# Routed experts on 23 blocks of gathered rows instead of masked dense tiles, in a gated attention and mixture-of-experts layer

## The chip, the cores and the metric

One core of a Trainium2 chip runs the whole kernel as one program with five instruction streams: TensorE (PE), VectorE (DVE), ScalarE (ACT), GpSimd (POOL) and SyncE (SP), which issues the plain DMAs. The streams are ordered among each other by semaphores only. The metric is the device time of one execution in microseconds (us); the profile's times are counted from the first instruction of its span.

## The reference

The input x has 4 sequences of 256 tokens with 256 features. The reference adds to it a gated attention part (fp8-rounded projections, self attention and cross attention over 64 context rows, 8 groups of two heads), and then a gated feed-forward part. Only the second is touched by the change. For T = 1024 tokens, E = 8 experts of width F = 176 and a shared expert of width 352:

```python
xf = layernorm(x).reshape(T, 256)
scores = sigmoid(xf @ w_router)                     # T x 8
top_vals, top_idx = top_k(scores, 2)
top_vals = top_vals / sum(top_vals)
combine[t, top_idx] = top_vals                      # zero for the six other experts
for e in range(8):
    he = silu(xf @ w1[e]) * (xf @ w3[e])            # w1, w3: 256 x 176
    out += combine[:, e:e+1] * (he @ w2[e])         # w2: 176 x 256
shared = silu(xf @ ws1) * (xf @ ws3) @ ws2          # ws1, ws3: 256 x 352
x = x + tanh(g_ffn) * (out + shared)
```

## The kernel before, in words

Each matrix product that needs fp32 accuracy is made of three 16-bit products: both operands are split in a head (fp16) and a tail (bf16, the rest), and head x head, head x tail and tail x head are summed in PSUM (`split3`). Heads are written by ACT, tails by DVE. The helper `mm` (line 278 of the profile) issues every matmul, `copy` (line 626) every plain copy or scaling on ACT.

Attention runs over 32 items (4 sequences x 8 groups), software-pipelined over PE, ACT, DVE and POOL. In the last two items, which have nothing more to project, the first feed-forward work begins: layer statistics of the first 6 token tiles (`MID` = 6 of 8 tiles of 128 tokens), their normalised rows (`moe_input`, into `stage`), their transposes, and the first weight tiles.

Feed-forward, before: the 8 experts and the shared one are laid side by side as one hidden layer of 8 x 176 + 352 = 1760 columns, cut in FT = 14 tiles of 128. Every token goes through every tile. It is done in two halves of 512 tokens, so 28 steps. In one step `up` makes the two hidden products (12 matmuls of 512 columns), `spread` multiplies the transposed combine weights `combT` with a selection matrix, so that each hidden row gets the weight of its expert for each token (1 matmul of 512), ACT makes the silu, DVE two products (`hidden`: `hmid`, `hfull`), ACT the head and DVE the tail of it, and two steps later `down` adds the tile's share of the output (12 matmuls of 256 columns) in PSUM banks 6 and 7. After the 14 tiles of a half `sums_out` adds the sums, times the gate, to `x_sb`.

Routing: `logits` on PE, sigmoid on ACT, then on DVE `route_first` and `route_second`, chains of small operations (each waits for the one before through `step`) that find the best and second-best expert of each token; the last four make the combine weights, which `routing_transposes` turns. The routing of tokens 512 to 1023 is done in the course of the steps of the first half.

Weights come through a ring of 4 slots: SP loads a tile of 768 columns, ACT writes its head to `whi` (`weight_heads`) and DVE its tail to `wlo` (`weight_tails`), and the slot is free for the load of the tile 4 later. Before, tiles 3 to 13 are split one by one in the steps of the first half; PE waits in each step for its own tile. In the profile this is line 1139 on DVE.

POOL has nothing to do in the feed-forward part but the two powers that give the reciprocal deviations (lines 1359 and 1362). SP's queue holds the weight loads and the two output stores (line 270), each after the `sums_out` of its half.

## Time and profile before

| | |
|---|---|
| median of 3 runs | 591.34 us (589.56 to 591.37) |
| the profiled execution | 590.99 us |
| its span, first to last instruction | 589.2 us |
| mean granted TensorE clock | 0.973 of full |
| PE busy | 538.5 us, 91% |
| DVE busy | 459.5 us, 78% |
| ACT busy | 379.1 us, 64% |
| POOL busy | 248.6 us, 42% |

Busy time is the union of an engine's instructions. A row of a timeline starts with start and duration in us; in square brackets stands how long the engine was idle before it and what released it. A row of a group ends with total busy time and the mean of one instruction in ns. A matmul's duration contains the time it takes through the array, and the next one starts while it is under way, so starts, not durations, show its cost in a row of many. The granted clock is a share of 2.4 GHz.

### The profile page before, as it was taken

Reading aid. Unit: us, or ns where it says so; the run is one execution under the profiler, and the core shown is the slowest. Engines: PE = TensorE matmul, PEld = TensorE weight load, DVE = VectorE, ACT = ScalarE, POOL = GpSimd, SP = SyncE. Lnnn points to the kernel's source line nnn. Section 1 sums busy time; section 2 is a strip of 40 time slices with the busy share of each in tenths; the row PEclk is TensorE's granted clock in tenths of the full one; section 3 lists DMA queues with packets and bytes.
Section 4 is the critical chain, followed back from the end, with each engine's and each line's share of the span. In section 5 each row is a group of like instructions: output and inputs, shape, how many; then the busy total and the mean of one; then the engine's idle time right before and its main releaser. Section 6 shows DMA issues by size and latency. Waiting matters only on the chain.

```text
span 589.2 us, 12726 instructions
## 1 busy us (share of the span) xinstructions
PE 538.5 (91%) x4500; PEld 412.4 (70%) x4500; DVE 459.5 (78%) x956; ACT 379.1 (64%) x1009; POOL 248.6 (42%) x300
## 2 busy tenths in 40 slices
PE   3978548999999999999999999999977999999996
PEld 3857536778888888888888888888855455555554
DVE  5967787788898888888888888888887786665543
ACT  1538766778778778878878878878856554532231
POOL 1111037556766756766766766766762000000000
PEclk9989787999999999999999999999988999999999
DMA  7635833000000000000000000000012030001001
GB/s 252 210 88 148 244 128 90 28 22 2 1 2 1 2 2 2 2 2 2 2 2 2 1 2 2 1 2 2 2 46 63 27 108 27 1 2 37 0 0 36
DMA packets 10412, 23.44 MB, mean 40 GB/s; under 512 B 2049, under 2 KB 4577, under 8 KB 10354
## 3 DMA queue, kind: packets, MB, share of 16 engines
q1 hardware_dynamic: 10354, 22.69, 12.8%
q8 instruction: 34, 0.56, 0.4%
q14 instruction: 24, 0.20, 0.1%
HBM read 19.54 MB, written 1.05 MB: 35 GB/s over the span
## 4 chain that ended last, share of the span: by engine, by line
PE 80%; DVE 9%; ACT 3%; SPq 2%; issue 2%; DMA 2%; POOL 2%; DVEq 0%; ACTq 0%
PE ps L278 66%; PE ps L379 6%; PE ps L430 4%; PE ps L436 2%; DMA ring<-in_wall 2%; DVE wlo L930 1%; POOL rstd L1303 1%; SPq L246 1%; SPq L245 1%; DVE bn L883 1%; DVE plo L1144 1%; POOL late L1324 1%; ACT late L626 1%; DVE negmax L1039 1%; DVE var L1006 0%
## 5 line engine op out<-in xcount | busy, mean ns | idle before, releaser
L1318 POOL TENSOR_SCALAR late<-late,rinv 128x256 f32<-128x256 f32 x128 | 69.7, 557 | 85.2 <-DVE rinv L1047 85.2
L278 PE MATMUL ps<-whi,xq 128*128 128x128 f16 (+1 forms) x512 | 92.2, 247 | 1.8 <-DVE wlo L930 1.1
L278 PE MATMUL ps<-wlo,xq 128*128 128x128 bf16 (+1 forms) x512 | 89.0, 247 | 0.0
L1309 POOL TENSOR_TENSOR qklo<-q,late 128x512 bf16<-128x512 f32 x64 | 74.2, 1159 | 21.0 <-DVE late L1027 21.0
L723 ACT ACTIVATE late<-ps,negmax 128x256 f32<-128x256 f32 x128 | 59.6, 470 | 34.0 <-DVE negmax L1039 34.0
L626 ACT ACTIVATE q<-ps,aff 128x512 f32<-128x512 f32 (+2 forms) x98 | 71.4, 729 | 9.2 <-PE ps L379 5.0
L1303 POOL TENSOR_TENSOR rstd<-var,mhalf 128x10 f32<-128x10 f32 x32 | 64.2, 2006 | 27.5 <-DVE var L1010 27.5
L278 PE MATMUL ps<-late,vuse 128*128 128x256 f32 x256 | 71.9, 410 | 0.2 <-ACT late L626 0.2
L278 PE MATMUL ps<-xq,whi 128*128 128x512 f16 x224 | 66.6, 379 | 0.9 <-DVE late L1243 0.7
L379 PE MATMUL ps<-cst,xn 128*128 128x128 f32 x320 | 53.5, 284 | 11.0 <-DVE xn L1018 5.1
L278 PE MATMUL ps<-phi,catq 128*128 128x256 f16 x256 | 57.6, 273 | 1.7 <-DVE catq L1081 1.7
L278 PEld LDWEIGHTS ps<-late,vuse 128*128 128x128 f32 x256 | 46.9, 202 | 16.1 <-ACT late L626 11.3
L278 PE MATMUL ps<-plo,catq 128*128 128x256 bf16 x256 | 57.6, 273 | 0.0
L278 PEld LDWEIGHTS ps<-whi,xq 128*128 128x128 f16 x512 | 50.4, 98 | 6.1 <-issue 1.7
L278 PEld LDWEIGHTS ps<-wlo,xq 128*128 128x128 f16 x512 | 50.4, 98 | 3.8
L1006 DVE TENSOR_REDUCE var<-sq 128x10 f32<-128x1280 f32 x32 | 47.5, 1485 | 6.7 <-ACT sq L700 6.6
L626 ACT ACTIVATE late<-late 128x512 f16<-128x512 f32 x28 | 17.6, 630 | 53.2 <-PE ps L278 43.9
L626 ACT ACTIVATE late<-ps,sm 128x256 bf16<-128x256 f32 x64 | 26.9, 471 | 35.1 <-PE ps L278 35.1
L278 PE MATMUL ps<-cst,ring 128*128 128x128 f32 x256 | 34.7, 301 | 15.2 <-DMA ring<-in_wall 15.2
L626 ACT ACTIVATE late<-ps 128x512 f32<-128x512 f32 (+1 forms) x72 | 43.3, 603 | 7.4 <-PE ps L278 6.7
L1039 DVE TENSOR_REDUCE negmax<-ps 128x2 f32<-128x512 f32 x64 | 43.4, 680 | 2.5 <-PE ps L278 2.5
L278 PEld LDWEIGHTS ps<-cst,ring 128*128 128x128 f32 x256 | 34.1, 216 | 16.0 <-issue 9.3
(161 smaller groups left out, 1351.0 us busy)
## 6 DMA issues: line engine op xcount, KB each, us to landing
ring<-in_wall SPq DMA_DIRECT2D x16, 512.0 KB, 4.2
ring<-in_ffn SPq DMA_DIRECT2D x13, 384.0 KB, 3.2
ring<-in_wp SPq DMA_DIRECT2D x8, 512.0 KB, 4.3
x_sb<-in_x SPq DMA_DIRECT2D x1, 1024.0 KB, 6.1
vxhi<-phi SPq DMA_DIRECT2D x8, 128.0 KB, 2.3
vxlo<-plo SPq DMA_DIRECT2D x8, 128.0 KB, 2.4
out<-x_sb SPq DMA_DIRECT2D x2, 512.0 KB, 2.9
ring<-in_t SPq DMA_DIRECT2D x3, 96.0 KB, 2.1
```

The source lines that it names most:

```text
L245: sp.dma_start(vxhi[to, b * G * D:(b + 1) * G * D], vshi[rows, b // 2, :]).then_inc(s["ld_vx"], 16)
L278: return nc.tensor.matmul(o, lhsT, rhs, start=start, stop=stop, **k)
L379: last = nc.tensor.transpose(bank(bk, P, h * S + t * P), xn[:, par, blk * D:(blk + 1) * D], ident)
L430: last = nc.tensor.transpose(bank(3 + h, P, tc * S + t * P), prob[:, (2 * h + t) * S + tc * P:(2 * h + t) * S + (tc + 1) * P], ident)
L436: last = nc.tensor.transpose(bank(6, P, h * P), probx[:, 2 * h * SC:(2 * h + 2) * SC], ident)
L626: return nc.scalar.activation(o, i, ACT.Identity, **k)
L723: last = nc.scalar.activation(prob[:, n * S:(n + 1) * S], bank(3 + h, S, (n % 2) * S), ACT.Exp, bias=negmax[:, n:n + 1], accum_out=rsum[:, ...
L1006: V.tensor_reduce(var[:, :], flat_sq[:, :].rearrange("p (g d) -> p g d", d=D), AX, ALU.add).then_inc(s["red_done"], 1)
L1039: V.tensor_reduce(negmax[:, 2 * h:2 * h + 2], bank(3 + h).rearrange("p (t s) -> p t s", t=2), AX, ALU.max, negate=True).then_inc(s["max_do ...
L1303: PL.tensor_tensor(rstd[:, :], var[:, :], mhalf[:, :], ALU.pow).then_inc(s["pow_done"], 1)
L1309: PL.tensor_tensor(qklo[:, cols], q32[:, cols], qk[:, cols], ALU.subtract).then_inc(s["qlo_done"], 1)
L1318: last = PL.tensor_scalar(prob[:, cols], prob[:, cols], rinv[:, n:n + 1], 1.0, ALU.mult, ALU.mult)
```

## The change

Instead of all tokens through all experts, each token goes only through its two.

- Routing yields positions. The one-hot choices of a tile (`chosen`) are multiplied on PE with triangular and all-ones matrices (`ranks`), which counts for each token how many before it chose the same expert; `positions` adds the expert's region (1024 rows each) and writes the row numbers of both choices. The two parts are now 6 tiles and 2 tiles, not 4 and 4.
- POOL writes the normalised rows (256 values, the token's number and its first position) by 16 indirect DMAs of 128 rows, one for each tile and choice, to a buffer `rows` in HBM (`send_rows`). SP has filled this buffer once before, right after the attention's weight loads.
- `block_map` computes on DVE, from the counts of each expert, which expert each of 23 blocks of 128 rows belongs to, where its weights lie (`weight_at`) and which rows to fetch; rows past an expert's count get a number out of bounds, and are skipped by the DMA. PE loads the 23 weight offsets into registers.
- Each block: POOL gathers 128 rows (`fetch_rows`), PE transposes them, ACT and DVE split them, PE makes both hidden products at once (6 matmuls of 352 columns), ACT and DVE the silu and product, PE transposes, ACT and DVE split, PE makes the output (6 matmuls of 256 columns), ACT copies it out, and POOL scatters it to a buffer `sums` in HBM (`send_sums`), row 2t or 2t+1 for the token t. There are 4 row buffers, 4 output buffers, and pairs of the others.
- After the blocks SP loads `sums` back in four parts into the ring, and DVE adds both rows of each token times their weights (`expert_sums`).
- The shared expert is 3 tiles for each half of the tokens. The first half's steps stand in the routing stage, the second half's behind the blocks.
- All weights (12 chunks of 1024 columns through the same ring) are split before the first block; POOL makes the tails of chunks 2, 3 and 5.
- `spread`, `routing_transposes`, the combine weights and the loops over the steps are gone.

The core of the diff, with the new functions:

```diff
+BLOCKS = 23
+ROOM = B * S
...
+            sp.dma_start(rows_hbm.rearrange("(p n) d -> p n d", p=P), cst[:, 0:ROW].unsqueeze(1).to_broadcast([P, E * ROOM // P, ROW])).then_inc(s["rows_set"], 16)
...
+                    tails_done(sp, q - RING)
...
+            for n in range(4):
+                sp.wait_ge(st_y[n], 16 * len(range(n, BLOCKS, 4)))
+            sp.wait_ge(s["f_hi"], CHUNKS)
+            tails_done(sp, CHUNKS - 1)
+            y_rows = sums_hbm.rearrange("(n p k) d -> p n (k d)", p=P, k=2)
+            for n in range(4):
+                sp.dma_start(y_in[n], y_rows[:, 2 * n:2 * n + 2, :]).then_inc(ld_y[n], 16)
+            for n in range(4):
+                sp.wait_ge(s["f_add"], 4 * n + 4)
+                sp.dma_start(out.rearrange("(n p) d -> p n d", p=P)[:, 2 * n:2 * n + 2, :],
+                             x_sb[:, :].rearrange("p (n d) -> p n d", n=NT)[:, 2 * n:2 * n + 2, :]).then_inc(s["st_out"], 16)
...
+            logits(0, 0, MID)
             up(0, 0, 0)
             out_project(ITEMS - 1)
             up(0, 1, 1)
+            input_transposes(MID, NT, 5)
+            ranks(0, 0, MID)
+            logits(1, MID, NT)
+            pe.wait_ge(s["acc_done"], ITEMS)
+            down(0, 0, 0)
+            up(0, 2, 0)
+            down(0, 1, 1)
+            ranks(1, MID, NT)
+            down(0, 2, 0)
+            pe.wait_ge(s["f_map"], 2)
+            at_reg = [pe.value_load(weight_at[0:1, b:b + 1], min_val=EBASE, max_val=EBASE + (E - 1) * EW) for b in range(BLOCKS)]
+            pe.wait_ge(s["f_hi"], CHUNKS)
+            tails_done(pe, CHUNKS - 1)
+            pe.wait_ge(s["blocks_set"], 1)
+            pe.wait_ge(s["f_sum"], 2)
...
+            def block_transposes(b):
+                pe.wait_ge(ld_row[b % 4], 16 * (b // 4 + 1))
+                wait(pe, "g_xlo", b - 1)
+                for c in range(C):
+                    last = nc.tensor.transpose(bank(b % 2, P, c * P), xg[b % 4][:, c * P:(c + 1) * P], ident)
+                last.then_inc(s["g_xT"], 1)
...
+            def block_up(b):
+                pe.wait_ge(s["g_xlo"], b + 1)
+                wait(pe, "g_h", b - 1)
+                for c in range(C):
+                    wc = bass.ds(at_reg[b] + c * 2 * F, 2 * F)
+                    last = split3(bank(2 + b % 2, 2 * F), xhi[b % 2][:, c * P:(c + 1) * P], xlo[b % 2][:, c * P:(c + 1) * P], whi[:, wc], wlo[:, wc], c == 0, c == C - 1)
+                last.then_inc(s["g_up"], 1)
...
+            def block_down(b):
+                pe.wait_ge(s["g_hlo"], b + 1)
+                wait(pe, "g_y", b - 1)
+                for c in range(2):
+                    wc = bass.ds(at_reg[b] + 4 * F + c * H, H)
+                    last = split3(bank(6 + b % 2, H), hThi[b % 2][:, c * P:(c + 1) * P], hTlo[b % 2][:, c * P:(c + 1) * P], whi[:, wc], wlo[:, wc], c == 0, c == 1)
+                last.then_inc(s["g_dn"], 1)
+            block_transposes(0)
+            block_transposes(1)
+            for b in range(BLOCKS + 2):
+                if b < BLOCKS:
+                    block_up(b)
+                if 1 <= b <= BLOCKS:
+                    hidden_transposes(b - 1)
+                if b >= 2:
+                    block_down(b - 2)
+                if b + 2 < BLOCKS:
+                    block_transposes(b + 2)
+            pe.wait_ge(s["g_y"], BLOCKS)
+            up(1, 0, 1)
+            up(1, 1, 0)
+            down(1, 0, 1)
+            up(1, 2, 1)
+            down(1, 1, 0)
+            down(1, 2, 1)
...
+            weight_heads(3)
+            scores_out(0, 0, MID)
+            weight_heads(4)
             silu_out(0, 0)
             silu_out(1, 1)
+            input_heads(1)
+            hidden_heads(0, 0)
+            weight_heads(5)
+            scores_out(1, MID, NT)
+            hidden_heads(1, 1)
+            silu_out(2, 0)
+            weight_heads(6)
+            hidden_heads(2, 0)
+            for q in range(7, CHUNKS):
+                weight_heads(q)
...
+            def block_out(b):
+                act.wait_ge(s["g_dn"], b + 1)
+                if b >= 4:
+                    act.wait_ge(st_y[b % 4], 16 * (b // 4))
+                copy(yb[b % 4], bank(6 + b % 2, H)).then_inc(s["g_y"], 1)
+            block_heads(0)
+            block_heads(1)
+            for b in range(BLOCKS + 2):
+                if b < BLOCKS:
+                    block_silu(b)
+                if 1 <= b <= BLOCKS:
+                    block_hidden_heads(b - 1)
+                if b >= 2:
+                    block_out(b - 2)
+                if b + 2 < BLOCKS:
+                    block_heads(b + 2)
+            silu_out(3, 1)
+            silu_out(4, 0)
+            hidden_heads(3, 1)
+            hidden_heads(4, 0)
+            silu_out(5, 1)
+            hidden_heads(5, 1)
...
+            def positions(part, t):
+                n = t.stop - t.start
+                dve.wait_ge(s["f_rank"], part + 1)
+                here = ps[:, 4, 64:64 + NT * E].rearrange("p (n e) -> p n e", n=NT)[:, t, :]
+                step(V.tensor_tensor(r_a[:, t, :], here, region.unsqueeze(1).to_broadcast([P, n, E]), ALU.add))
+                step(V.tensor_tensor(r_at[:, :, t, :], r_o[:, :, t, :], r_a[:, t, :].unsqueeze(1).to_broadcast([P, 2, n, E]), ALU.mult))
+                step(V.tensor_reduce(r_pos[:, :, t], r_at[:, :, t, :], AX, ALU.add))
+                V.tensor_copy(xrow[:, t, H + 1:H + 2], r_pos[:, 0, t].unsqueeze(2))
+                step(V.tensor_copy(row_to[:, :, t], r_pos[:, :, t]))
+                dve.sem_inc(s["f_pos"], 1)
...
+            route_first(0, early)
...
+            hidden(0, 0)
+            dve.wait_ge(s["f_rs"], 2)
+            moe_input(MID, NT)
+            route_second(0, early)
+            input_tails(1)
+            positions(0, early)
+            hidden_tails(0, 0)
+            hidden(1, 1)
+            route_first(1, late_)
+            route_second(1, late_)
+            hidden_tails(1, 1)
+            hidden(2, 0)
+            positions(1, late_)
+            block_map()
+            hidden_tails(2, 0)
...
+            def block_rows(b):
+                dve.wait_ge(ld_row[b % 4], 16 * (b // 4 + 1))
+                step(V.scalar_tensor_tensor(half_to[:, b:b + 1], xg[b % 4][:, H + 1:H + 2], row_id[:, b:b + 1], xg[b % 4][:, H:H + 1], ALU.not_equal, ALU.add))
+                V.tensor_tensor(y_to[:, b:b + 1], half_to[:, b:b + 1], row_far[:, b:b + 1], ALU.add).then_inc(s["g_to"], 1)
...
+            for q in range(4, CHUNKS):
+                if q not in GPSIMD_TAILS:
+                    weight_tails(q)
+            sums_out(0)
...
+            block_tails(0)
+            block_tails(1)
+            for b in range(BLOCKS + 2):
+                if b < BLOCKS:
+                    block_rows(b)
+                    block_hidden(b)
+                if 1 <= b <= BLOCKS:
+                    block_hidden_tails(b - 1)
+                if b + 2 < BLOCKS:
+                    block_tails(b + 2)
+            hidden(3, 1)
...
+            def expert_sums(q):
+                dve.wait_ge(ld_y[q], 16)
                 for k in range(2):
+                    if k:
+                        dve.wait_ge(s["f_add"], 4 * q + 2)
+                    else:
+                        dve.wait_ge(s["f_sum"], 2 if q < 2 else 4)
+                    for n in range(2):
+                        v = x_sb[:, (2 * q + n) * H:(2 * q + n + 1) * H]
+                        ins = V.scalar_tensor_tensor(v, y_in[q][:, n, k * H:(k + 1) * H], gates[:, k, 2 * q + n:2 * q + n + 1], v, ALU.mult, ALU.add)
+                        ins.then_inc(s["f_add"], 1)
+            expert_sums(0)
+            expert_sums(1)
             sums_out(1)
+            expert_sums(2)
+            expert_sums(3)
...
+            def send_rows(first, end):
+                for n in range(first, end):
+                    for k in range(2):
+                        PL.indirect_dma_start(rows_hbm[:, :], bass.IndirectOffsetOnAxis(ap=row_to[:, k, n:n + 1], axis=0), xrow[:, n, :], None).then_inc(s["rows_out"], 16)
+            def fetch_rows(b):
+                if b >= 4:
+                    pool.wait_ge(s["g_xT"], b - 3)
+                    pool.wait_ge(s["g_to"], b - 3)
+                PL.indirect_dma_start(xg[b % 4][:, :], None, rows_hbm[:, :], bass.IndirectOffsetOnAxis(ap=row_from[:, b:b + 1], axis=0),
+                                      bounds_check=E * ROOM - 1, oob_is_err=False).then_inc(ld_row[b % 4], 16)
+            def send_sums(b):
+                pool.wait_ge(s["g_to"], b + 1)
+                pool.wait_ge(s["g_y"], b + 1)
+                PL.indirect_dma_start(sums_hbm[:, :], bass.IndirectOffsetOnAxis(ap=y_to[:, b:b + 1], axis=0), yb[b % 4][:, :], None,
+                                      bounds_check=2 * B * S - 1, oob_is_err=False).then_inc(st_y[b % 4], 16)
             item(ITEMS - 1, 1, project_next=False, transpose_next=False)
+            weight_tails(2)
+            weight_tails(3)
             pool.wait_ge(s["f_ve"], 2)
             PL.tensor_tensor(rs8[:, MID:NT], ve[:, MID:NT], mhalf[:, MID:NT], ALU.pow).then_inc(s["f_rs"], 1)
+            pool.wait_ge(s["acc_done"], ITEMS)
+            PL.memset(phi_flat[:, 0:at[0]], 0.0).then_inc(s["blocks_set"], 1)
+            weight_tails(5)
+            pool.wait_ge(s["f_pos"], 1)
+            pool.wait_ge(s["rows_set"], 16)
+            send_rows(0, MID)
+            pool.wait_ge(s["f_pos"], 2)
+            send_rows(MID, NT)
+            pool.wait_ge(s["f_map"], 1)
+            pool.wait_ge(s["blocks_set"], 1)
+            pool.wait_ge(s["rows_out"], 16 * 2 * NT)
+            for b in range(4):
+                fetch_rows(b)
+            for b in range(BLOCKS):
+                if b + 4 < BLOCKS:
+                    fetch_rows(b + 4)
+                send_sums(b)
```

## Rows read from the trace of the kernel before

**Rows 1.** Page: span; busy us (share) xinstructions of each engine
```profile
span 589.2 us, 12726 instructions
...
PE 538.5 (91%) x4500; PEld 412.4 (70%) x4500; DVE 459.5 (78%) x956; ACT 379.1 (64%) x1009; POOL 248.6 (42%) x300
```

**Rows 2.** Stretches: length, busy us (xinstructions) by engine, PE clock, DMA share, GB/s
```profile
466.30:584.40 118.10, 117.50 (x710) 64.99 (x710) 70.91 (x116) 44.30 (x70) 0.00 (x0) 1.00 0.09 25
60.00:120.00 60.00, 41.23 (x330) 34.18 (x330) 45.89 (x81) 39.08 (x83) 24.30 (x23) 0.83 0.38 117
```

**Rows 3.** Chain of waits, order of time: start, us, what
```profile
520.82 60.65 PE ps L278 x350
```

**Rows 4.** Timeline of TensorE, 446 to 462 us
```profile
446.18 0.28 PE L278 MATMUL ps<-phi,catq 128*128 128x256 f16 x1 [1.65 <-DVE catq L1081]
...
447.83 0.27 PE L278 MATMUL ps<-plo,catq 128*128 128x256 bf16 x1
447.94 1.04 PE L430 MATMUL ps<-cst,late 128*128 128x128 f32 x8
...
461.23 0.59 PE L278 MATMUL ps<-xq,whi 128*128 128x512 f16 x2
...
461.88 0.59 PE L278 MATMUL ps<-xq,whi 128*128 128x512 f16 x2
```

**Rows 5.** Timeline of VectorE, 448 to 464 us
```profile
448.61 0.94 DVE L1139 TENSOR_TENSOR wlo<-ring,whi 128x768 bf16<-128x768 f32 x1
...
461.38 0.19 DVE L1225 TENSOR_TENSOR q<-q 128x32 f32<-128x32 f32 x1
461.61 0.18 DVE L1226 CAST q<-q 128x32 f16<-128x32 f32 x1
```

**Rows 6.** Timeline of GpSimd, 438 to 465 us
```profile
438.35 1.15 POOL L1309 TENSOR_TENSOR qklo<-q,late 128x512 bf16<-128x512 f32 x1 [0.36 <-DVE late L1027]
...
440.00 0.73 POOL L1357 MEMSET whi<- 128x768 f16 x1
...
463.97 0.71 POOL L1362 TENSOR_TENSOR rs<-ve,mhalf 128x2 f32<-128x2 f32 x1 [12.83 <-DVE ve L889]
```

**Rows 7.** Groups by shape, whole span: busy us, mean ns, idle before
```profile
L1303 POOL TENSOR_TENSOR rstd<-var,mhalf 128x10 f32<-128x10 f32 x32 | 64.2, 2006 | 27.5 <-DVE var L1010 27.5
...
L1063 DVE SCALAR_TENSOR_TENSOR x_sb<-ps,pscale,x_sb 128x512 f32<-128x512 f32 x32 | 23.9, 747 | 0.0
...
L1056 DVE TENSOR_TENSOR pxTlo<-ps,pxThi 128x256 bf16<-128x256 f32 x32 | 13.6, 424 | 1.6 <-ACT pxThi L626 1.3
...
L626 ACT ACTIVATE pxThi<-ps 128x256 f16<-128x256 f32 x32 | 12.8, 401 | 4.4 <-PE ps L436 4.4
...
L1144 DVE TENSOR_TENSOR plo<-ring,phi 128x1024 bf16<-128x1024 f32 x8 | 9.7, 1217 | 2.9 <-ACT phi L626 2.9
...
L626 ACT ACTIVATE phi<-ring 128x1024 f16<-128x1024 f32 x8 | 8.0, 1053 | 0.0
```

**Rows 8.** DMA: GB/s in 40 slices; issues: xcount, KB each, us to landing
```profile
GB/s 252 210 88 148 244 128 90 28 22 2 1 2 1 2 2 2 2 2 2 2 2 2 1 2 2 1 2 2 2 46 63 27 108 27 1 2 37 0 0 36
...
ring<-in_wall SPq DMA_DIRECT2D x16, 512.0 KB, 4.2
...
vxhi<-phi SPq DMA_DIRECT2D x8, 128.0 KB, 2.3
```

**Rows 9.** Instructions of line 278 in 520 to 581 us: duration ns min/median/max
```profile
L278 PEldq FUSED_REGOPS  x60: 46/46/74, 535.5 to 576.5; - x60
```

**Rows 10.** Instructions of line 270, the output store in SP's queue
```profile
L270 SPq DMA_DIRECT2D out<-x_sb x2: 395/396/398, 532.4 to 585.9; - x2
```

**Rows 11.** Line 1035 on VectorE: duration ns min/median/max, first and last start
```profile
L1035 DVE TENSOR_TENSOR qklo<-q,late x32: 424/426/1277, 87.8 to 438.5; 128x256 bf16<-128x256 f32 x32
```

**Rows 12.** Timeline of the end
```profile
584.42 1.41 DVE L1262 SCALAR_TENSOR_TENSOR x_sb<-ps,gate,x_sb 128x512 f32<-128x512 f32 x2 [1.58 <-PE ps L278]
585.86 0.40 SPq L270 DMA_DIRECT2D out<-x_sb  x1
```

545 lines of the change are left out of this document (275 added, 270 removed).

## The prediction, made before the changed kernel was run

> **What bounds the kernel now.** I read the totals first [rows 1]: TensorE is busy for 91% of a span of 589.2 us. The profiled execution took 591.0 us, so 1.8 us lie around its span; the median of the runs shown is 591.3. Then the stretches [rows 2]: from 466.3 to 584.4 us, the feed-forward part, PE is busy for 117.5 of 118.1 us at a clock of 1.00, DVE for 70.9 and ACT for 44.3, POOL not at all. The chain of waits agrees [rows 3]: it stays on the matmuls of the helper line 278 in one piece of 60.65 us. So this stretch is bound by matmul columns and by little else. It holds 28 steps (14 hidden tiles of each half of the tokens), thus 118.1/28 = 4.22 us each. Their columns explain it: three 512-column matmuls start within 0.65 us, 0.217 each, and fifteen 256-column ones within 1.65 us, 0.11 each [rows 4]; a step has 12 of the first (up), one more (spread) and 12 of the second (down), 13 x 0.217 + 12 x 0.11 = 4.1.
>
> **What the change takes away.** Of the 28 steps, 6 stay (the shared expert, 3 tiles a half) without spread: 12 x 0.217 + 12 x 0.11 = 3.9 us each. The blocks add, per block: up with 6 matmuls of 352 columns (0.217 x 352/512 = 0.149, so 0.9), 4 transposes of 128 columns (eight take 1.04 us [rows 4], so 0.55), down with 6 x 0.11 = 0.7; 2.15 us. PE's work falls from 118 to 6 x 3.9 + 23 x 2.15 = 73 us. If PE stayed the bound, 45 us would go. The question is what is late next, and there are three stages.
>
> **Stage 1, up to the first block.** Where routing starts little moves: the last item loses a DVE weight tail of 0.94 us and the partial tile [rows 5], and gains four transposes and longer chunks; I take 0, within 1 either way. The rstd of the last two token tiles is ready at 463.97 + 0.71 = 464.7 [rows 6], as before. From there DVE works in order:
> moe_input of two tiles 0.8; route_second(0) of 9 dependent small steps, which start 0.23 apart [rows 5], 2.1 with its copy; input_tails 0.7; positions(0) 1.1; hidden_tails(0) and hidden(1) 1.4; then logits(1), the sigmoid and route_first(1) 1.6; route_second(1) 1.7; hidden_tails(1) 0.7; hidden(2) 0.7 and PE's down(1) and ranks(1) 1.2; positions(1) 1.1; block_map, whose 8 small steps give 1.9 and whose 184- and 552-element ones about 3.3, 5.2; hidden_tails(2) 0.7. That sums to 19.0, so DVE is at 483.7 us where before it was deep in the steps. Only then come the weight tails of chunks 4 and 6 to 11. Tail 4 (1.22 for 1024 columns [rows 7]) frees the slot for chunk 8 at 484.9. A 512 KB load lands 4.2 us after issue, and at 252 GB/s [rows 8] the next ones follow 2.1 us apart: chunk 11, the short one, is there at 494.9. Its head and tail (1.05 and 1.22 for a whole chunk [rows 7], less here) end at 496.7. sums_out(0) is 2 x 0.75 [rows 7], so PE passes its wait for f_sum at 498.2. The gates' four small steps lie beside the first transposes.
> Beside that, two queues may be later. PE stands from 485.1 (down(2) ended) at 23 loads of a register. No row has one: PE's register operations take 0.05 us [rows 9] at the low end; at the high end I take a small DMA's 2.3 us [rows 8], the nearest thing that fetches from memory. Up to 0.57 us each they are hidden, and I take that they are, as the nearer row is the register operation's. POOL starts its 16 scatters after a memset of 3944 words (768 fp16 took 0.73 [rows 6], so 4 to 7 us from 464.7) and the tail of chunk 5 (twice 1.15 [rows 6]), thus at 472.
>
> **The price of an indirect transfer on POOL** has no row. From below: SP's queue is held 0.40 us by a plain DMA [rows 10]. From above: POOL's power takes 2.0 us for ten elements a lane [rows 7], loop work of the kind that 128 row addresses would need. I take c = 1.15, between them and the row of a 512-column POOL operation [rows 6]. A landing takes 2.3 us from issue for 128 KB [rows 8]; of that I keep 1.9 behind c. Then the scatters end at 472 + 16 x 1.15 = 490.4, land at 492.3, and the first gather is there at 495.4, hidden under 498.2.
> The port: DVE's L1035 has a median of 426 ns and one of 1277, at 438.5 [rows 11], just while POOL's L1309 ran (438.35 to 439.50 [rows 6]); it waited for POOL. DVE's weight tails read two SBUF tiles too, and meet 16 scatters. If each of six tails waits for one, that is 6 x 1.15 = 7 us; if an indirect transfer doesn't hold the port, 0. I take 2. Stage 1 ends at about 500 us.
> That is what the Trainium skill says in SBUF — State Buffer, Who interferes with whom: a DVE instruction with two SBUF inputs contends with a GpSimd instruction that reads SBUF, and the pair is locked for the whole instruction. By that rule, and if the descriptor work reads all the while, the 7 us would stand and the sum be 5 us longer; the trace shows it for a tensor operation only.
>
> **Stage 2, the blocks.** Four row buffers are gathered ahead, but POOL's order is fetch(b+4), send(b), fetch(b+5), and send(b) waits for y(b). So the gather of block b+5 is issued only when block b is finished. PE's order puts transposes(b+5) at the end of its step b+3, and down(b+2), in step b+4, stands behind them. That closes a loop over two blocks: copy-out of y on ACT (a 256-column copy out of PSUM 0.40 [rows 7], hops and drain 0.3), send c, fetch c, landing 1.9, then on PE transposes 0.3, up 0.9, transposes 0.3, down 0.7. Sum: 0.7 + 2.3 + 1.9 + 2.2 = 7.1, with hops on POOL 7.2. PE is then busy for 60% of the time, in bursts; in the stretch 60 to 120 us, where it is busy 69%, the granted clock is 0.83 [rows 2]. That adds up to 0.45 to PE's part; I take 0.3: 7.5 us for two blocks, 3.75 a block. The floors are lower: PE 2.15, ACT three copies of 0.40 and a silu near it, 1.6; DVE two of 0.42 [rows 7], a product and two tiny steps, 1.6 (up to 2 more if each meets POOL). So POOL's round trip sets the pace, not an engine's work. The first two blocks are out at 8.4; block 19 after nine more rounds, 67.5; the last three have their rows already and go at 2.5, 7.5. That is 83.4, with the last copy 84: 584 us.
>
> **Stage 3, behind the blocks.** PE waits for the last y, then does up, up, down, up: 3 x 2.6 + 1.3 = 9.1. The last tile's product, head and tail are 0.7 + 0.6 + 0.7 with hops, 2.3; its down lies beside what follows. So DVE is free at 595.4. The loads of y have landed by then (last send at 585, landed 587, first load at 591, second 593). expert_sums are four chunks of four 256-column operations, each half of 747 ns and the fixed part, 0.43 [rows 7], so 1.75 a chunk: two, 3.5; sums_out(1) 1.5; two more, 3.5: 603.9. From DVE's last end before to the end of the span it was 589.2 - 585.83 = 3.4 [rows 1, 12], and the store is half as long now: 3.2. Span 607, execution 1.8 more: 609 us, 3% slower. The shared half here is no cover for the blocks; it covers the last scatter and the loads.
>
> **Rivals.** *The round trip is short* (faster or level). If POOL takes 0.4 or less for a transfer, as SP does, the loop is 0.7 + 0.8 + 1.9 + 2.2 = 5.6 and less, the clock stays up, and the pace falls toward the engines' 2.4. At 5.6 a block costs 2.8 and the end is 498 + 66 + 23 + 2 = 589 us; at the floor, 498 + 6 + 22 x 2.4 + 25 = 582. It decides from a round of 5.8 us, 2.9 a block: below that the change is faster. For it: the work really falls by 45 us. Against it: four things in a row, and 35 us of serial routing and 23 of tail. I give 586 for it.
> The Trainium skill has a rule for this, DMA: Bandwidth & Descriptors, Anatomy of one DMA: about 2.0 us plus bytes over 436 GB/s a transfer, mostly the write's receipt, with the descriptors small. As an estimate of that page, 2.3 for 132 KB and little for c, the round would be 5.4 and the time 588 us.
> *POOL is dear.* If c is 2.0, as the power, the round is 9.2, scatters end at 504, the first block starts near 509, and the sum is 609 + 9 + 9 x 1.7 = 633 us. For it: an address for each of 128 rows.
> *The clock halves or PE loads are dear.* At 1.2 GHz in the blocks, PE's 2.2 become 4.4 and the round 9.4: 609 + 9 x 1.9 + 3 = 629. Register loads of 1.2 us each move the first block to 513: 622. I give 625 for the pair.
>
> **How the numbers follow.** About 0.3% is what can be told from no change here. My forecast (600 to 618, at 609) gets 0.45; the short round trip 0.20, of which 0.15 faster and 0.05 level; dear POOL 0.18; clock or loads 0.17. Faster 0.15, same 0.05, slower 0.80. The range goes from 588, the loop at SP's price, to 634, the dear POOL's; it leaves out the engines' floor and a sum of both dear cases.
>
> **What would show it.** In the changed profile: POOL's transfers at 1.15 us and y copies in pairs 7.5 us apart; ACT's and DVE's first block operations near 500 us; the waits of PE's row transposes ending on a DMA; a granted clock near 0.85 in the blocks; last DVE sum near 604. It is wrong if blocks follow each other at about 2.5 us with PE waiting for ACT or DVE, if the row transposes never wait, or if the first block starts after 510.

## The result, and the profile after

The changed kernel takes 619.23 us (median of 4, 615.77 to 623.57) against 591.36 us for the kernel before beside it: a ratio of 1.048, 95% interval 1.041 to 1.056, slower by 4.8%. The profiled execution took 617.94 us, its span is 616.1 us.

From the page of the changed kernel (busy us and share of the span by engine; the span in 40 slices; the chain that ended last by engine):

```profile
span 616.1 us, 12650 instructions
...
PE 500.7 (81%) x4312; PEld 401.6 (65%) x4317; DVE 460.2 (75%) x1038; ACT 384.0 (62%) x1052; POOL 320.6 (52%) x364
...
PE   4977658899999999999999999999684417555683
...
POOL 1111045576676666766767667666536733555530
PEclk9989778999999999999999999999896757999897
...
PE 65%; DVE 11%; DMA 7%; POOL 6%; issue 5%; ACT 3%; SPq 2%; POOLq 0%; DVEq 0%; ACTq 0%
```

Against [rows 1] PE has 38 us less work (500.7 for 538.5), and the span is 27 us longer. The last 12 slices show where: PE is at 6, 8, 4, 4, 1, 7, 5, 5, 5, 6, 8, 3, where before it was full to the end [rows 2]. The granted clock falls with it. The chain, which before stayed on PE's matmuls [rows 3], has 7% of DMA and 6% of POOL.

Three times of the trace cut the new part in its stages: PE's first row transposes start at 505.57 (I had about 500), ACT's last copy of a y starts at 592.36 (584), the span ends at 616.1 (607). So stage 1 was 5.6 us late, the blocks took 86.8 us instead of 84, the rest 23.7 instead of 23. That is 9.1 of the 10.2 us between 609 and the median; the rest is that the median lies 1.3 us above the profiled execution, and rounding.

**Stage 1.** Timeline of PE of the changed kernel (start us, us, engine, line; in brackets the idle time before and its releaser):

```profile
489.63 0.40 PE L329 MATMUL ps<-whi,late 128*128 128x256 f16 x1 [7.29 <-DVE late L1357]
...
491.95 0.42 PE L329 MATMUL ps<-whi,late 128*128 128x256 f16 x1
505.57 1.09 PE L649 MATMUL ps<-cst,phi 128*128 128x128 f32 x4 [13.20 <-issue]
```

and the line that loads the weight offsets (duration in ns min/median/max, first and last start):

```profile
L638 PEldq TENSOR_LOAD <-xn x23: 294/301/706, 489.7 to 504.6; - x23
L638 PEldq FUSED_REGOPS  x23: 146/146/165, 490.3 to 505.0; - x23
L638 PEldq SEQ_ASSERT  x23: 18/18/24, 490.5 to 505.2; - x23
```

PE's 13.2 us of idleness ahead of the first block are put down to "issue": it waited for nobody, its own queue worked through 23 register loads, one every 0.68 us (22 steps in the 14.9 us between the first and the last start), each a load of 0.30, a register operation of 0.15 and gaps. They stand behind PE's last output product of the shared half, which waited for DVE's last hidden tail (488.88 + 0.69 = 489.57), and behind the block map, whose last step ended at 488.7.

Timeline of DVE of the same kernel:

```profile
463.82 3.77 DVE L1222 TENSOR_SCALAR stage<-x_sb,mv,rs 128x256 f32<-128x256 f32 x2 [0.22 <-POOL rs L1562]
...
471.15 1.94 DVE L1319 COPY stage<-xn 128x6 f32<-128x6 f32 x1
...
481.53 0.69 DVE L1352 TENSOR_TENSOR late<-ps,xq 128x512 f32<-128x512 f32 x1 [3.77 <-ACT xq L904]
...
488.88 0.69 DVE L1357 TENSOR_TENSOR late<-late 128x512 bf16<-128x512 f32 x1
...
502.58 1.40 DVE L1409 SCALAR_TENSOR_TENSOR x_sb<-ps,gate,x_sb 128x512 f32<-128x512 f32 x2
```

and of POOL:

```profile
463.74 3.38 POOL L1564 MEMSET phi<- 128x3944 f32 x1
470.94 2.12 POOL L1535 TENSOR_TENSOR wlo<-ring,whi 128x1024 bf16<-128x1024 f32 x1 [3.81 <-ACT whi L701]
...
490.75 1.96 POOL L1541 DMA_INDIRECT rows<-stage,xn  x1 [0.30 <-issue]
...
494.29 0.96 POOL L1541 DMA_INDIRECT rows<-stage,xn  x1 [0.31 <-issue]
501.55 1.17 POOL L1548 DMA_INDIRECT phi<-rows,xn  x1 [6.30 <-DMA rows<-stage,xn]
```

More was late by then. DVE's two normalisations, 0.74 us where nothing runs beside them, took 3.77, side by side with POOL's memset of 3.38; a copy of 6 words a lane took 1.94, side by side with POOL's tail of chunk 5 (470.94). Then DVE stood for 3.77 us ahead of 481.53, waiting for ACT's silu and so for PE, whose 24 matmuls of down and up ahead of that silu (from 474.15 to about 480.7) ran for the most part at a granted clock of 0.50, that is 1.2 GHz (the stretch; the clock is the third figure from the end):

```profile
474.10:479.20 5.10, 4.83 (x17) 2.64 (x19) 3.25 (x15) 0.63 (x1) 3.89 (x4) 0.50 0.23 81
```

By the prediction's own prices they take 3.9 us; they took 6.6. One scatter (490.75) took 1.96 instead of 0.96, beside DVE's weight tails. And the last scatter, issued at 494.3, landed 6.3 us after its issue had ended, beside the last weight loads, so that the first gather started only at 501.6.

**The blocks.** The chain of waits of the changed kernel, one round of two blocks (start us, us, what):

```profile
547.46 0.44 PE ps L649 x2
547.90 0.89 PE ps L329 x6
548.79 0.22 PE ps L666 x2
549.01 0.67 PE ps L329 x6
...
549.70 0.39 ACT phi L701
...
550.21 0.53 issue
...
550.95 1.02 POOL sums L1555
...
552.28 2.81 DMA phi<-rows,xn
...
555.13 0.44 PE ps L649 x2
```

PE's row transposes start at 547.46 and again at 555.13: 7.67 us for two blocks. Between them lie four matmul groups on PE (2.2), the copy of y on ACT, POOL's send (1.02 and 0.31 until the next), and the gather, 2.85 from its issue to PE's start. This is the loop of the prediction, row for row.

### The profile page after: what moved, and what is told of

Same layout as the page of the kernel before. It is cut to its first block, busy times and chain, and to the rows that moved or that the text cites. A ratio compares the mean times of both kernels' runs of the same rounds, so it can differ in the third digit from the quotient of the medians.

```text
span 616.1 us, 12650 instructions
## 1 busy us (share of the span) xinstructions
PE 500.7 (81%) x4312; PEld 401.6 (65%) x4317; DVE 460.2 (75%) x1038; ACT 384.0 (62%) x1052; POOL 320.6 (52%) x364
## 4 chain that ended last, share of the span: by engine, by line
PE 65%; DVE 11%; DMA 7%; POOL 6%; issue 5%; ACT 3%; SPq 2%; POOLq 0%; DVEq 0%; ACTq 0%
PE ps L329 51%; PE ps L430 6%; DMA phi<-rows,xn 5%; PE ps L481 4%; POOL rows L1541 3%; PE ps L487 2%; DMA ring<-in_wall 2%; POOL sums L1555 1%; ACT phi L701 1%; DMA rows<-stage,xn 1%; DVE stage L1222 1%; DVE x_sb L1447 1%; PE ps L649 1%; DVE bn L978 1%; DVE wlo L1025 1%
## 5 line engine op out<-in xcount | busy, mean ns | idle before, releaser
L701 ACT ACTIVATE phi<-ps 128x256 f16<-128x256 f32 (+2 forms) x71 | 28.3, 402 | 44.1 <-PE ps L649 35.6
L329 PE MATMUL ps<-whi,phi 128*128 x184 | 47.0, 314 | 0.9 <-DVE phi L1386 0.7
L329 PE MATMUL ps<-cst,ring 128*128 128x128 f32 x256 | 35.3, 304 | 14.9 <-DMA ring<-in_wall 14.9
L649 PE MATMUL ps<-cst,phi 128*128 128x128 f32 x46 | 11.0, 331 | 42.8 <-DMA phi<-rows,xn 29.7
```

What stands on the lines that cost most here:

```text
L329: return nc.tensor.matmul(o, lhsT, rhs, start=start, stop=stop, **k)
L649: last = nc.tensor.transpose(bank(b % 2, P, c * P), xg[b % 4][:, c * P:(c + 1) * P], ident)
L701: return nc.scalar.activation(o, i, ACT.Identity, **k)
```

## The experiments

Each was compared with the kernel before on the same chip, whose median was 590.1 to 591.4 us; where two changed kernels ran on different chips, their ratios compare better than their medians. T0 below is the start of the first row transposes, Y the start of the last copy of a y, the tail the time from Y to the end of the span; they are those of one profiled execution each. Some runs test one term of the sum, some add up what was learned.

One thing has to be known for reading T0. The code up to the routing is the same in all of these kernels, and yet DVE's normalised rows of the last two tiles start at 463.82 in the changed kernel and anywhere from 461.42 to 464.67 in the others. So T0 alone moves by up to 3 us without an edit; stage 1 proper is T0 less that start, 41.75 us in the changed kernel.

**Sends one block late.** POOL gathers block b + 4 and then sends y(b - 1) instead of y(b), so a gather no longer stands behind the end of a block.

```diff
                 if b + 4 < BLOCKS:
                     fetch_rows(b + 4)
-                send_sums(b)
+                if b >= 1:
+                    send_sums(b - 1)
+            send_sums(BLOCKS - 1)
```

> The changed kernel with one edit in POOL's order: the scatter of block b-1, not b, stands behind the gather of block b+4. Buffers, engines and work are the same. Theory (POOL's order closes a round trip): y copies came 7.66 us apart for two blocks; now the same round spans three blocks, 2.6 a block, and POOL's own 1.33 + 1.33 = 2.66 becomes the bound. The blocks fall from 87 us to about 65, the time from 619 to 597. Rival 1 (the landing of a gather, 2.8 us, or the four row buffers set the pace): order changes nothing, within 2 us of 619. Rival 2 (PE at the low clock sets the pace): at most 3 us gained, pace above 3.5.

Measured: 593.06 us (589.83 to 595.25), ratio 1.003 (1.001 to 1.005). T0 505.2, Y 567.7: the blocks took 62.5 us instead of 86.8, and everything else stayed. POOL's timeline of this kernel:

```profile
522.04 1.02 POOL L1555 DMA_INDIRECT sums<-phi,xn  x1 [0.30 <-issue]
523.37 1.02 POOL L1548 DMA_INDIRECT phi<-rows,xn  x1 [0.31 <-issue]
524.70 1.02 POOL L1555 DMA_INDIRECT sums<-phi,xn  x1 [0.30 <-issue]
...
533.18 1.03 POOL L1555 DMA_INDIRECT sums<-phi,xn  x1 [0.82 <-ACT phi L701]
```

Its transfers follow each other every 1.33 us, 2.66 us a block, with a wait for a y copy (the last row) here and there. So the order of two calls in POOL's queue cost 24 us of blocks, and by the medians 26 of the 28 us that the change lost. It also shows what comes next: not PE's 2.15, but POOL's two transfers.

**The last tails earlier.** Tails 4, 6 and 7 move ahead of the shared expert's third tile on DVE, head 7 ahead of a silu on ACT; slots come free sooner, and the weight loads no longer meet the last scatter.

```diff
             hidden_tails(1, 1)
+            weight_tails(4)
+            weight_tails(6)
+            weight_tails(7)
             hidden(2, 0)
             positions(1, late_)
```

> The changed kernel with the weight tails of chunks 4, 6 and 7 on DVE, and the heads of 6 and 7 on ACT, moved to where both stand idle (DVE 477.8 to 481.5), ahead of positions(1) and block_map. Theory (the late weight loads collide with the last row scatters, whose landing took up to 7.9 us instead of 2.9, and end stage 1): loads of chunks 8 to 11 are over before the last scatter, which lands at 498; the first row transposes go from 505.6 to about 502, time 615 to 616. Rival (POOL's chain of 16 scatters, 20 us, bounds stage 1 by itself): less than 1 us, as the chain isn't shorter.

Measured: 619.56 us (619.08 to 621.95), ratio 1.050. The first gather was issued at 498.63 instead of 501.55, T0 was 503.53, 2.0 us sooner, and put down to "issue" again: the register loads. But the normalised rows had started 1.4 us sooner too (462.39), so stage 1 proper was only 0.6 us shorter (41.14). The last scatter did land sooner, 2.7 us after its issue had ended instead of 6.3, as the theory says; the 615 to 616 us it forecast missed, as the loads held PE. Y was 593.88, 1.5 us later, so the blocks took 90.4 us. What made them longer is settled by the experiment with added matmuls below.

**Register loads in the blocks.** Three offsets are loaded ahead, then one in each step.

```diff
-            at_reg = [pe.value_load(...) for b in range(BLOCKS)]
+            for b in range(3):
+                load_offset()
...
                 if b >= 2:
                     block_down(b - 2)
+                load_offset()
```

> The changed kernel with PE's 23 register loads spread: three ahead of the blocks, one more in each block's step, behind its down and ahead of the next row transposes. Theory (stage 1 ends with these loads: 23 of them from 489.7 to 505.2, 0.66 each, and the transposes at 505.6): the wait then ends with sums_out(0) at 504.0, so the first transposes come 1 to 1.5 us earlier, and no more, as the weight tails stand right behind. In the blocks the loads fall into the wait for the gather. Time 617.5. Rival (loads cost PE's queue in each block, as it has its own 0.66 to do before the transposes): 23 x 0.66 = 15 us slower in the worst case.

Measured: 619.43 us (618.01 to 621.98), ratio 1.050. PE's timeline of this kernel:

```profile
504.09 0.66 PE L657 MATMUL ps<-cst,phi 128*128 128x128 f32 x2 [11.85 <-DMA phi<-rows,xn]
```

"issue" has become a wait for the first gather, and the start moved by 1.5 us only (stage 1 proper 40.38, so 1.4), as the gather stood close behind. Y was 595.1, the blocks 91.0 us. That is no price of the loads in the blocks: x_early, which has none there, took 90.4, both at a granted clock of 0.84 in the blocks. The loads were the last of three things, not the only one.

**Both.**

> Both edits, the early weight tails and the spread register loads. Each alone is stopped by the other (and the gathers, first one issued at 498.6 in x_early, landed near 501.5): theory, together the first row transposes come at 501.6 instead of 505.6, and the time is 615, if the clock in the blocks stays that of the changed kernel; x_early had 2 us less before the blocks, and lost them in the blocks at a mean clock of 0.75. Rival (stage 1 doesn't end with the loads): 619 again.

Measured: 618.17 us (614.34 to 620.13), ratio 1.049. T0 500.52, 5 us sooner; but the normalised rows had started 2.4 us sooner (461.42), so the two together bring 2.6 us of stage 1 (39.10), a little more than the 0.6 and 1.4 of each alone. Y is 588.8, and in the median of the runs 1 us is left, which the intervals (1.046 to 1.051 against 1.041 to 1.056) do not tell from nothing; the forecast of 615 missed.

**Memset later.** POOL's memset waits for DVE's normalised rows (`f_x1`).

```diff
             pool.wait_ge(s["acc_done"], ITEMS)
+            pool.wait_ge(s["f_x1"], NT)
             PL.memset(phi_flat[:, 0:at[0]], 0.0)
```

> The changed kernel with POOL's memset of 3944 columns held until moe_input's last tile is written (one wait more on POOL). Theory (POOL and DVE shut each other out: two moe_input operations took 3.77 us instead of 0.8 while the memset ran 3.38): moe_input is back at 0.8, everything to the first scatter comes 3 us earlier, and the time falls by 2 to 3 us, to 616.5. Rival (moe_input was long for another reason, the power's late result): 0, or a loss, as POOL's tail of chunk 5 comes later.

Measured: 616.76 us (614.56 to 617.92), ratio 1.043 (against 1.048, whose interval reaches down to 1.041); T0 503.82, and as the normalised rows started only at 464.67, stage 1 proper took 39.15 us, 2.6 less: as much as both edits before together, and what was forecast. DVE's timeline of this kernel

```profile
464.67 0.74 DVE L1222 TENSOR_SCALAR stage<-x_sb,mv,rs 128x256 f32<-128x256 f32 x2 [0.22 <-POOL rs L1562]
465.32 0.20 DVE L1303 SCALAR_TENSOR_TENSOR xn<-xn 128x48 f32<-128x48 f32 x1
...
467.27 1.66 DVE L1308 CAST xn<-xn 128x8 f16<-128x8 f32 x1
468.97 2.05 DVE L1309 COPY stage<-place 128x6 f32<-128x6 f32 x1
```

beside POOL's

```profile
465.52 3.38 POOL L1565 MEMSET phi<- 128x3944 f32 x1 [0.89 <-DVE stage L1222]
468.87 2.12 POOL L1535 TENSOR_TENSOR wlo<-ring,whi 128x1024 bf16<-128x1024 f32 x1
```

show what happened: the normalisation is at 0.74 again, and the lock has moved to a cast of 8 words (1.66 us, until the memset ends) and a copy of 6 words (2.05, until POOL's tail ends; both take 0.17 in the changed kernel, where the memset is over before them). The scalar_tensor_tensor of 465.32, like the tensor_tensor and tensor_reduce rows after it, ran at its usual 0.2 beside the same memset. The Trainium skill (SBUF — State Buffer, Who interferes with whom) says that copies, casts and tensor_scalar can enter a mode that takes the port pair shared with GpSimd, and then contend with it, and that operations with two SBUF inputs contend only with a GpSimd instruction that reads SBUF; this run agrees, 0.74 us against 3.77 where the memset ran beside it, and 0.2 for the two-input rows beside the same memset. It does not hold for every pair of neighbours: in the changed kernel a copy of 2 words at 483.03 took 0.18 beside the scatter of 483.01.

**Shared second half first.** The steps that stood behind the blocks stand ahead of them.

```diff
             down(0, 2, 0)
+            up(1, 0, 1)
+            up(1, 1, 0)
+            pe.wait_ge(s["f_sum"], 2)
+            down(1, 0, 1)
+            up(1, 2, 1)
+            down(1, 1, 0)
+            down(1, 2, 1)
             pe.wait_ge(s["f_map"], 2)
```

> The changed kernel with the second half of the shared expert ahead of the blocks, in the wait for the last weight chunks, instead of behind them. Theory (behind the blocks it covers the last scatter and the loads of the sums, some 8 us of its 13): the end, 23.7 us from the last y to the end of the span, becomes about 16, and the stage before the blocks grows by 3 to 5 as DVE's products stand ahead of the last weight tails: 615 to 617. Rival (PE idles 13 us there anyway, so it is free): 611.

Measured: 629.01 us (626.79 to 631.43), ratio 1.063: 10 us worse than the changed kernel, where both forecasts (615 to 617, and 611) had it better. PE's timeline of this kernel:

```profile
504.44 0.28 PE L329 MATMUL ps<-whi,late 128*128 128x256 f16 x1 [0.98 <-DVE late L1358]
...
519.86 1.09 PE L656 MATMUL ps<-cst,phi 128*128 128x128 f32 x4 [13.94 <-issue]
```

The 23 loads now stood behind the shared half, so T0 was 519.9. The tail became 17 us instead of 23.7: moving the half is worth 7 us behind the blocks and costs 15 ahead of them (stage 1 proper 56.70) if it is put in front of the loads. The blocks, 92.8 us at a clock of 0.84, took 6 us more on top.

**All of it.** One block of lag, tails and heads early (tail 5 on DVE too), loads in the blocks, and a memset of 1544 words instead of 3944 behind `f_x1`.

> All edits that gained or should: the scatter one block later in POOL's order; early weight tails; register loads spread; POOL's memset held behind moe_input and cut to the 1544 columns that need it; chunk 5's tail on DVE, so that POOL has nothing ahead of its scatters. Theory: first scatter at 469 instead of 473.5, the last landed at 492, first gather landed at 495.5, so the blocks start 10 us earlier than in the changed kernel and go at POOL's 2.66: 593 - 9 = 584, faster than before the change (590.9). Rival (DVE's chain to block_map, 488.8, and the tails behind it bound stage 1 whatever POOL does): first block at 500, 588.

Measured: 588.36 us (585.73 to 590.65, 12 runs), ratio 0.997 (0.995 to 0.999). T0 496.57, Y 561.5, tail 23.7. T0 is 9.0 us earlier than in the changed kernel, 7.0 of them in stage 1 proper (34.77) and 2.0 ahead of it. So the rival's time came, 588, but not its reason, a first block at 500; the theory's T0 came nearly, but not its 584. Of the 8.7 us against x_lag1 4.7 are left in the medians: 1.7 had come from ahead of stage 1, and the blocks took 64.9 us, 2.4 more. PE stood idle for 10.5 us ahead of them, and the clock was 0.50 from 490 to 500, 0.94 from 500 to 510.

**All of it, and the shared half first.**

> The kernel x_all with the second half of the shared expert ahead of the blocks. x_shared_first lost 14 us before the blocks since the register loads waited behind it, and gained 3.5 behind them. Theory (with the loads out of the way PE's idle time before the first gather takes the shared half): 3 us more before the blocks, 5 less behind them, 582. Rival (the shared half is the best cover that the last scatters and the loads of the sums have): 586 or more.

Measured: 588.97 us (586.42 to 590.72, 12 runs), ratio 0.998. The tail is 16.9 us, and T0 507.1: again the rival's time (586 or more), for another reason than the one it gave. ACT's timeline of this kernel

```profile
499.56 0.63 ACT L711 ACTIVATE late<-late 128x512 f16<-128x512 f32 x1 [1.48 <-DVE late L1363]
500.09 3.67 ACT L711 ACTIVATE whi<-ring 128x1024 f16<-128x1024 f32 x4
```

and DVE's

```profile
501.17 4.36 DVE L1240 TENSOR_TENSOR wlo<-ring,whi 128x1024 bf16<-128x1024 f32 x4 [0.26 <-ACT whi L711]
505.45 1.41 DVE L1424 SCALAR_TENSOR_TENSOR x_sb<-ps,gate,x_sb 128x512 f32<-128x512 f32 x2
```

show what held the first block: the heads and tails of the last four chunks, whose loads were issued by 478 and landed within 6.3 us, stood in both queues behind the shared half's last silu, and PE waited for sums_out(1) (505.45) before its first transposes, though only the first output product writes those banks.

**The shared half fitted in.** The same work, laid where each queue has room.

```diff
             ranks(1, MID, NT)
+            up(1, 0, 1)
             down(0, 2, 0)
+            up(1, 1, 0)
...
             hidden_heads(2, 0)
-            for q in range(8, CHUNKS):
-                weight_heads(q)
+            weight_heads(8)
+            silu_out(3, 1)
+            weight_heads(9)
+            weight_heads(10)
...
-            pe.wait_ge(s["f_sum"], 2)
...
                 wait(pe, "g_y", b - 1)
+                if b == 0:
+                    pe.wait_ge(s["f_sum"], 4)
```

> The run with all edits (588.36 us, ratio 0.997) left PE idle from 474 to 483 and from 486 to 497 at a granted clock of 0.50, while the shared expert's second half cost some 7 us behind the blocks. The run with all edits and the shared half ahead did not gain, and its timeline names why: ACT wrote the heads of chunks 8 to 11 only after the last silu step (500.1), DVE their tails after it (501.2), and sums_out(1) stood ahead of the first block's tails (505.5). Here the second half's steps are laid between the routing's: up(1, 0) before down(0, 2), the heads and tails of the last chunks between the silu steps, PE's wait for both parts of sums_out moved from the first transposes to the first output product. My theory (the shared half costs nothing in PE's idle time as long as nothing that the first block needs is queued behind it): first row transposes still near 497 (496 to 500), blocks 62 to 65 us, no later than 564 for the last y copy, tail 17: span 577 to 582, and 580 to 585 us measured, ratio 0.98 to 0.99. The rival (the extra steps collide on DVE with the block map or on the port with the scatters, so that the first gather comes late): first transposes near 503 to 507 and 586 to 590 us, as in the run with the shared half ahead.

Measured: 579.75 us (578.92 to 580.61), ratio 0.983 (0.981 to 0.984). T0 497.21, Y 560.0, tail 17.0. The first theory holds: in PE's idle time the shared half costs 0.6 us at the start, and it takes 6.7 off the end. The blocks are 2.1 us shorter than in x_all too (62.8 for 64.9), at a granted clock of 1.00 instead of 0.94; ahead of them, where PE now has work, the clock was 0.86 instead of 0.67.

**Two blocks of lag.** The same kernel with send_sums(b - 2).

> The same with send_sums two blocks behind instead of one. If POOL's two transfers of 1.33 us are all that bounds a block, nothing is left to gain: the same time within 1 us (blocks 61 to 63 us, 2.66 a block). If the send's wait for the y copy still holds POOL up in part of the rounds (the chain of the run with all edits goes through POOL's sends, gathers' landings and PE by turns), 1 to 3 us faster. If y buffers become scarce (four of them; a copy waits for the landing of the send four blocks before, now sent a block later), slower by 2 us or more.

Measured: 575.01 us (573.68 to 577.46), ratio 0.975 (0.973 to 0.978): 4.7 us faster, more than the second theory's 1 to 3, and the first is refuted. T0 497.29, Y 555.0: 57.7 us of blocks instead of 62.8. The stretch of the blocks in this kernel (busy us of each engine, granted clock, DMA share, GB/s):

```profile
497.00:555.00 58.00, 50.44 (x368) 36.84 (x368) 33.78 (x117) 30.76 (x92) 41.70 (x41) 1.00 0.24 70
```

and what POOL's sends waited for from 500 to 570 us with one block of lag

```profile
POOL sums L1573 <- ACT phi L712: 3.8, 3, 1.9
...
POOL sums L1573 <- DVE xn L1411: 2.9, 5, 1.7
POOL sums L1573 <- PE ps L664: 1.7, 2, 1.4
```

and with two:

```profile
POOL sums L1573 <- DVE xn L1411: 1.3, 3, 0.7
POOL sums L1573 <- ACT phi L712: 0.8, 1, 0.8
...
POOL sums L1573 <- PE ps L664: 0.3, 1, 0.3
```

8.4 us of waits in front of the sends for other engines have become 2.4. PE is busy for 50.4 of 58 us. This version beats both kernels.

**Two blocks of lag alone** in the changed kernel.

> The changed kernel with one edit alone: send_sums two blocks behind instead of none. With a lag of one it took 593.06 us; first row transposes 505.2, last y copy 567.7, 62.5 us of blocks. With all other edits a second block of lag took the blocks from 62.8 (497.21 to 560.04) to 57.7 us (497.29 to 554.97), because POOL no longer waited for a y copy or for row numbers and had its transfers 1.33 us apart throughout. If that holds by itself, blocks of 57 to 58.5 us here too, and 588 to 589.5 us, ratio near 0.996. If in this kernel the blocks start at a clock of 0.50 and PE, not POOL, is late in the first ten of them, the second block of lag is worth less, 1 to 2 us: 591 to 592.

Measured: 590.55 us (588.65 to 594.08, 12 runs), ratio 1.001 (0.999 to 1.003). T0 504.3, Y 563.8, 59.5 us of blocks. Against one block of lag that is 2.5 us by the medians, but the two ran on different chips: by the ratios it is 1.1 us, and the intervals (1.001 to 1.005 and 0.999 to 1.003) overlap. In the profiled runs the blocks are 3.0 us shorter, 59.5 for 62.5. The clock was 0.55 from 500 to 510 and 1.00 from 510 on, as in x_lag1 (0.51 and 1.00). From 512.28 to 557.40 POOL's transfers start 1.33 us apart without a break: there POOL is the bound, and nothing is left for more lag.

**Idle PE filled.** The kernel with the early tails, and 8 matmuls that nobody reads in each round.

```diff
+                if 2 <= b < BLOCKS - 2:
+                    for _ in range(8):
+                        mm(bank(b % 2, H, H), ident16[:, :], whi[:, 0:H], True, True, skip_group_check=True)
                 if b + 2 < BLOCKS:
                     block_transposes(b + 2)
```

> The changed kernel with the early tails (x_early, 619.56 us, first transposes 2 us earlier, blocks 3.5 us longer) and 8 matmuls of 256 columns more in each of 19 rounds, on data that nobody reads, ahead of the wait for the gathered rows. If the gain of the early start was lost to the granted clock (two blocks took 8.3 to 9.2 us where the clock was 0.83, 7.66 where it was 1.00), more work on PE holds the clock near 1.00, two blocks take 7.7 us, and the blocks 87 to 88 us instead of 90.4: the kernel 1 to 3 us faster than x_early, 616 to 618 us. If the loop is bound by the transfers alone and the clock has no part, the same 619 to 620. If the 0.9 us of added matmuls a block fall on the loop, up to 19 x 0.45 us slower: 625 or more.

Measured: 613.07 us (612.27 to 614.11), ratio 1.039, so 6.5 us faster than without them, more than twice the 1 to 3 that the clock's theory had asked for; the others are refuted. The same stretch of 80 us in the kernel with early tails

```profile
510.00:590.00 80.00, 52.47 (x318) 37.38 (x316) 28.90 (x101) 27.03 (x80) 37.83 (x37) 0.85 0.15 45
```

in the one with added matmuls

```profile
510.00:590.00 80.00, 65.39 (x511) 50.67 (x510) 30.41 (x107) 30.37 (x89) 41.84 (x41) 1.00 0.16 48
```

and in the changed kernel:

```profile
510.00:590.00 80.00, 50.35 (x341) 36.65 (x339) 30.57 (x109) 28.71 (x85) 38.19 (x38) 0.93 0.15 47
```

PE was busy for 52.5 us at a clock of 0.85 and was now busy for 65.4 at 1.00, and the blocks took 83.0 us (504.14 to 587.10) instead of 90.4. So most of what x_early lost in its blocks it lost to the clock: a stretch of the loop lies on PE, and at 0.85 it is longer. The other kernels with the uncut loop stand in the same order, with the granted clock from T0 to Y beside the time of the blocks: 83.0 us at 0.97 (x_early_fill), 86.8 at 0.91 (the changed kernel), 88.2 at 0.88 (x_early_lazy), 88.5 at 0.86 (x_memset), 90.4, 91.0 and 92.8 at 0.84 (x_early, x_lazy, x_shared_first). In x_early the row transposes of one parity stood at 535.39, 544.47, 551.80, 560.18 and 569.37, 8.5 us apart; in the filled one at 532.59, 540.21 and 547.54, 7.5.

## Why the prediction came out as it did

The direction and the mechanism of the blocks held, and the time lies in the range of 588 to 634. It is not inside the forecast's own band of 600 to 618, which had a chance of 0.45: 619.23 is 1.2 us above it and 10 us above the 609 it was added up to. The step that failed is stage 1, with 5.6 us; the blocks gave 2.8 and the end 0.7. What pushed the time up came in part from the rival of dear register loads, as one more wait of stage 1, not as the 13 us it had put on them.

- **PE no longer the bound, 45 us of work gone:** 38 by the page, 500.7 for 538.5. Part of the missing 7 is the clock, which makes the same work longer: at 0.50 of 2.4 GHz, thus 1.2 GHz, 256-column matmuls start 0.21 apart (489.63 and 489.82 and on), where [rows 4] had 0.11.
- **The loop over two blocks, 7.5 us:** 7.67 at a clock of 1.00, up to 9.2 where it was lower. x_lag1 shows that the cause is the one named: cutting the loop at its send alone took 24 us from the blocks. Inside it terms were off against each other, and that the sum came so near is in part luck: from the end of y's last matmul to the start of the send 1.25 us instead of 0.7, POOL's send 1.33 instead of 1.15, the gather up to PE's start 2.85 instead of 3.05, and no loss to the clock in this round, where I had 0.3.
- **c = 1.15:** the transfers take 0.96 (scatter) and 1.02 (gather, send) and start 1.27 and 1.33 apart, 0.12 to 0.18 more each than I took. From issue to PE 2.85 us for 3.05. The bounds 0.4 and 2.0 were wide, and the middle was right; the two rivals that hung on them, the short round trip and the dear POOL, fell with this row.
- **The clock in the blocks:** 0.93 from 510 to 590 in the profiled run, not 0.85 throughout. In x_early it was 0.85. It moves from one version to the next and within one run, between 0.83 and 1.00, and is worth some 7 us (90.4 against 83.0 us of blocks in x_early and x_early_fill). This was a term of 0.3 a round; as a spread of the result it was missing.
- **Stage 1 ends at 500:** this step failed, in three chains. *"23 loads of a register ... hidden, and I take that they are"* was wrong: 0.68 us each, over the 0.57 that would have been hidden, and from 489.7 on, not 485.1. *"DVE is at 483.7"*: it was there at 489.57, 5.9 us late, though it had begun 0.9 us sooner than I took. 3.0 + 1.8 us of that are the two rows in which DVE stood locked beside POOL. I had charged the port with 2 us, at the weight tails; the lock struck a tensor_scalar beside a memset and a copy beside POOL's own weight tail instead, which I had not priced at all. Most of the rest is the wait of 3.77 us for the last silu: I had 1.2 us of waiting for PE in this part of the sum and no loss to the clock, which was 0.50 there. At the tails the port cost one scatter 1.0 us. *"First gather there at 495.4"*: the scatters ended at 495.25 instead of 490.4, 1.9 us of that by their 1.27 for my 1.15, 1.5 by their later start; then the last one needed another 6.3 us to land, where I had 1.9, so the gather was there at 504.1 in x_lazy. Since all three chains ended within 1.5 us of each other in the changed kernel, x_early brought 0.6 us of stage 1 and x_lazy 1.4, two together 2.6. Taking away the lock of the normalisation (x_memset) brought 2.6 alone: it stands ahead of both DVE's and POOL's chain, and PE's loads wait for DVE.
- **23 us behind the blocks:** 23.7. The 7 us of the shared half in it were real (x_all_fit: 17.0).
- **The floors:** I had given PE 2.15, ACT and DVE 1.6, and 2.4 for the short round trip. I never priced POOL's own work when nothing waits, 2 x 1.33 = 2.66 a block; this is what bounds the blocks once the loop is cut (x_lag2). From T0 to Y it makes somewhat less than 23 x 2.66 = 61 us, as the first four gathers stand ahead of T0 and the last sends behind Y: 59.5 in x_lag2. With 41.6 us of stage 1 and 23.7 behind the blocks that is 124.8 us from the normalised rows on. Before, it was 589.2 - 464.7 = 124.5 from the same point. So the change with the loop cut comes out even with the kernel before (x_lag2: 1.001): what it takes from PE, POOL and the stages around the blocks give back. What went below it came mostly from these stages: in x_all_fit_lag2 stage 1 is 6.2 us shorter than in x_lag2, the end 6.7, and the blocks 1.8.

What stays open: what decides the granted clock in one version and not in the other was not taken apart; the runs show only what it costs. That the weight loads delay the last scatter is shown by moving them together with heads and tails (x_early), not by moving them alone. How much each edit of the full set brings by itself with lag is not known either. A version with fewer transfers per block wasn't tried.

## What to carry to other kernels

In a pipeline with buffers, write down for each queue what stands behind each wait: a send that waits for the end of block b ahead of the gather for block b + 4 undoes four buffers, and one or two blocks of lag in the sends cost one line. Price serial small things per piece on the queue where they stand (23 register loads, 16 scatters, 46 transfers), as their sum, not their share of busy time, makes a stage. When several chains end together, a cut at the end of one shows little; look for what stands ahead of all of them, measure a stage from its own start rather than from the start of the span, and look where the gain went, which may be the clock.

## What the runs showed of the hardware that I had not expected

- Register loads from SBUF on PE's queue: 0.68 us each, 23 of them 15.5 us, with the engine idle.
- An indirect transfer of 128 rows of 1 KB: POOL 0.96 to 1.02 us busy and 0.31 until the next; when a DVE weight tail runs beside it up to 1.97 (one of 16 in the changed kernel, four in x_all, all within the stretches of DVE's tails). From issue a gather or a send lands in 2.1 to 4.0 us, the last scatter beside weight loads at 254 GB/s in 7.9.
- A POOL memset of 3.38 us stops a DVE tensor_scalar or cast until it ends (3.77 and 1.66 us for 0.74 and 0.17), and lets two-input operations pass. A POOL tensor_tensor of 2.12 us does the same to a copy of 6 words (1.94 and 2.05 us for 0.17).
- Useless matmuls in PE's waits made a kernel 6.5 us faster, as the granted clock from 510 to 590 us went from 0.85 to 1.00.
